# A Mamba block with feed-forward on 8 cores: two weight pieces in flight and another order of steps

### What does this kernel compute?

```python
x = x + layernorm(block(layernorm(x)))   # block: forward and backward mamba, proj, layernorm
x = x + layernorm(ffn(layernorm(x)))     # x: 16 x 256 x 128
# mamba, D_INNER 256, D_STATE 16, time step by time step:
delta = softplus(dt @ dt_w.T + dt_b);  A = -exp(Alog)
dA  = exp(delta * A);  dBu = delta * B * u
h   = dA * h + dBu;    y = sum over states (h * C)
out = (y + u * Dp) * silu(z) @ out_w.T
# ffn, hidden 512:
h = silu(x @ w1.T * s1) * (x @ w2.T * s2)
h = gelu(h @ h1.T * s);  h = gelu(h @ h2.T * s);  out = h @ w3.T * s
```

### Which lines change?

The five lists are replaced. The six feed-forward pieces (w1, w2 of 256 KB, four halves of 512 KB) get two semaphores in turn, and a piece is issued once the piece two before it has landed. They stood in a row behind rep03, with a wait for all six at each of the a and b matmuls; now they are spread over SyncE's list, with one wait ahead of the first such matmul. The longer lists are cut to the parts up to the first units.

```diff
--- before.py
+++ after.py
@@ ORDER @@
 ORDER = {
-    "pe": steps("f0:xT taps f0:in1 f0:in0 f0:in3 f0:in2 f0:bt0 f0:xd0 we f0:dt1 f0:xd1 f0:dt0 f1:xT f0:dt3 f1:in2 f1:in3 "
-                 "f0:dt2 f0:dut0 f1:in0 f1:in1 f0:rep_delta f0:dut1 dbu0 dbu1 f0:z0 f0:z1 f0:z3 dbu2 f0:z2 dbu3 dbu4 f0:bt1 "
-                 "f0:dut2 f1:xd1 dbu5 f1:xd0 f0:dut3 dbu6 f1:dt0 f1:dt3 dbu7 sums0 dbu8 dbu9 f1:dt1 dbu10 sums1 dbu11 dbu12 "
-                 "f1:dt2 dbu13 f1:bt0 dbu14 f1:dut0 sums2 dbu15 f1:dut1 f1:z1 dbu16 f1:bt1 f1:z0 dbu17 dbu18 f1:z3 dbu19 "
-                 "sums3 dbu20 b0:combine dbu21 dbu22 sums4 dbu23 f1:z2 f1:dut2 f1:dut3 dbu24 dbu25 sums5 b0:xT dbu26 b0:a3 "
...
-    "act": steps("tables_exp f0:xT a_exp tables_silu f0:silu_u1 f0:silu_u0 f0:silu_u3 f0:xd0 f0:bt0 f0:silu_u2 "
-                 "tables_softplus f0:sp1 f0:xd1 f0:sp0 f1:xT f0:sp2 f0:sp3 tables_silu f1:silu_u2 tables_exp f0:dut0 decay0 "
-                 "decay1 f0:dut1 decay2 decay3 tables_silu f0:silu_z3 f0:silu_z2 f0:silu_z1 f1:silu_u1 f1:silu_u3 f0:silu_z0 "
-                 "f1:silu_u0 tables_exp decay4 f0:dut2 decay5 f1:xd1 f1:xd0 decay6 f0:dut3 decay7 decay8 decay9 decay10 "
-                 "decay11 decay12 tables_softplus f1:sp0 f1:sp3 f1:sp2 f1:sp1 tables_exp decay13 decay14 f1:dut0 decay15 "
...
-    "dve": steps("f0:stats f0:aggr f0:var f0:norm tap_cols fold f0:conv1 f0:conv0 f0:conv3 f0:conv2 f1:stats f1:aggr f1:var "
-                 "f1:norm d_diag we f0:du1 p12 f1:conv2 f1:conv3 a_neg f1:conv0 f1:conv1 scan0 scan1 scan2 scan3 f0:diag1 "
-                 "scan4 scan5 scan6 scan7 gate0 scan8 scan9 scan10 gate1 scan11 scan12 f1:diag0 scan13 scan14 scan15 scan16 "
-                 "gate2 scan17 scan18 f1:diag1 gate3 f1:du2 scan19 scan20 b0:stats_a b0:aggr_a b0:var_a scan21 scan22 "
...
-    "pool": steps("f0:rstd w3 f1:rstd f0:du0 f0:diag0 f0:du3 f0:du2 prod0 prod1 prod2 prod3 prod4 prod5 prod6 prod7 prod8 "
-                 "prod9 prod10 f1:du0 prod11 prod12 f1:du3 f1:du1 prod13 prod14 prod15 prod16 prod17 prod18 prod19 prod20 "
-                 "b0:rstd_a prod21 prod22 b0:rstd_b b0:rstd_c prod23 prod24 prod25 prod26 prod27 prod28 prod29 prod30 prod31 "
...
-    "sp": steps("affine c00 dstore01 cl00 rep_direct rep01 c01 dstore03 dstore02 cl01 rep02 rep03 ffn0 ffn1 ffn2 ffn3 ffn4 ffn5 "
-                 "c10 c11 cl10 dstore10 dstore12 dstore13 rep10 rep13 dstore11 rep11 rep12 cl11 out0 out1 out2"),
+    "pe": steps("taps f0:xT f0:in1 f0:in0 f0:in2 f0:in3 we f0:xd0 f0:bt0 f0:dt1 f0:xd1 f1:xT f0:dt0 f0:dt2 f1:in2 f1:in3 f0:dt3 "
+                 "f0:rep_delta f1:in1 f1:in0 f0:dut0 f0:z2 dbu0 f0:z3 f0:z0 dbu1 f0:z1 dbu2 f0:dut1 f0:bt1 f1:xd1 dbu3 f1:xd0 dbu4 "
+                 "f0:dut3 dbu5 f1:dt3 f0:dut2 dbu6 dbu7 sums0 dbu8 dbu9 f1:dt1 f1:dt0 f1:dt2 dbu10 sums1 dbu11 dbu12 dbu13 f1:dut0 "
+                 "f1:bt0 dbu14 f1:z0 f1:z1 dbu15 sums2 f1:bt1 f1:dut1 dbu16 dbu17 dbu18 dbu19 sums3 dbu20 b0:combine dbu21 f1:z2 "
+                 "dbu22 dbu23 f1:z3 f1:dut2 sums4 dbu24 f1:dut3 dbu25 dbu26 dbu27 sums5 dbu28 b0:xT b0:a1 b0:a0 b0:a2 dbu29 b0:b1 "
...
+    "act": steps("tables_exp a_exp f0:xT tables_silu f0:silu_u1 f0:silu_u0 f0:xd0 f0:bt0 f0:silu_u3 f0:silu_u2 tables_softplus "
+                 "f0:sp1 f0:xd1 f1:xT f0:sp0 f0:sp2 f0:sp3 tables_exp decay0 decay1 f0:dut0 decay2 tables_silu f1:silu_u3 "
+                 "f1:silu_u1 f0:silu_z3 f1:silu_u0 f0:silu_z0 f0:silu_z2 f1:silu_u2 f0:silu_z1 tables_exp decay3 f0:dut1 f1:xd1 "
+                 "decay4 f1:xd0 decay5 decay6 decay7 decay8 f0:dut3 f0:dut2 decay9 decay10 tables_softplus f1:sp2 f1:sp0 f1:sp3 "
+                 "f1:sp1 tables_exp decay11 decay12 decay13 decay14 f1:dut0 decay15 tables_silu f1:silu_z0 tables_exp decay16 "
+                 "decay17 decay18 decay19 tables_silu f1:silu_z1 f1:dut1 tables_exp decay20 decay21 decay22 decay23 decay24 "
...
+    "dve": steps("f0:stats f0:aggr f0:var f0:norm d_diag a_neg tap_cols f1:stats f0:conv1 f0:conv0 f0:conv3 f0:conv2 f1:aggr "
+                 "f1:var f1:norm p12 fold we f0:du1 f1:conv2 f1:conv3 f1:conv0 f1:conv1 scan0 scan1 scan2 f0:diag1 scan3 scan4 "
+                 "scan5 scan6 scan7 scan8 gate0 scan9 scan10 gate1 scan11 scan12 scan13 scan14 f1:diag0 scan15 scan16 scan17 gate2 "
+                 "f1:du2 scan18 scan19 gate3 f1:diag1 scan20 b0:stats_a b0:aggr_a scan21 b0:var_a scan22 b0:centre b0:affine "
...
+    "pool": steps("f0:rstd f1:rstd f0:du0 f0:diag0 f0:du2 prod0 prod1 prod2 f0:du3 prod3 prod4 prod5 prod6 prod7 prod8 f1:du0 prod9 "
+                 "prod10 prod11 f1:du3 prod12 prod13 f1:du1 prod14 prod15 prod16 prod17 prod18 prod19 prod20 b0:rstd_a prod21 "
+                 "prod22 prod23 b0:rstd_b prod24 b0:rstd_c prod25 prod26 prod27 prod28 prod29 prod30 prod31 prod32 prod33 w3 "
+                 "prod34 prod36 b1:rstd_a prod37 prod38 b1:rstd_b b1:rstd_c b2:rstd_a b2:rstd_b b2:rstd_c b0:rstd_d b1:rstd_d "
...
+    "sp": steps("affine c00 ffn1 cl00 rep_direct dstore03 dstore01 dstore02 rep01 ffn0 rep02 ffn2 c01 c10 rep03 cl01 ffn3 cl10 "
+                 "dstore10 dstore12 dstore11 dstore13 rep10 rep12 rep11 c11 ffn4 cl11 rep13 ffn5 out0 out1 out2"),
...
@@ -312,7 +311,8 @@
         x_in = [sem(f"x_in{s}") for s in range(SEQS)]
         w_alog, w_cols, w_taps, w_in = sem("w_alog"), sem("w_cols"), sem("w_taps"), [sem("w_in0"), sem("w_in1")]
         padded, w_z = sem("padded"), sem("w_z")
-        w_front, w_comb, w_w3, w_affine, w_ffn = (sem(n) for n in ("w_front", "w_comb", "w_w3", "w_affine", "w_ffn"))
+        w_front, w_comb, w_w3, w_affine = (sem(n) for n in ("w_front", "w_comb", "w_w3", "w_affine"))
+        w_ffn = [sem(f"w_ffn_{n}") for n in ("even", "odd")]
         const_ok, zeros_ok, picked, edges_ok = (sem(n) for n in ("const_ok", "zeros_ok", "picked", "edges_ok"))
 
         TAKEN = {(e, k): sem(f"{e}_{k}") for e in ("pe", "act", "dve", "pool") for k in STREAMS + ("setup",)}
@@ -414,12 +414,16 @@
                 elif step[:3] == "ffn":
 
                     piece = int(step[3:])
+                    landed = w_ffn[piece % 2]
+                    if piece >= 2:
+
+                        sp.wait_ge(landed, 16 * (piece // 2))
                     if piece < 2:
-                        load((w1T, w2T)[piece][:, :], w[("w1_t", "w2_t")[piece]], w_ffn)
+                        load((w1T, w2T)[piece][:, :], w[("w1_t", "w2_t")[piece]], landed)
                     else:
                         of, to = (("h1_t", h1T), ("h2_t", h2T))[(piece - 2) // 2]
                         half = slice(HT // 2 * (piece % 2), HT // 2 * (piece % 2 + 1))
-                        load(to[:, half, :], w[of][:, half, :], w_ffn)
+                        load(to[:, half, :], w[of][:, half, :], landed)
                 elif step == "rep_direct":
                     rep_direct()
                 elif step[:3] == "out":
@@ -1016,7 +1020,9 @@
                     pe.wait_ge(gated, (NQ, len(TILES) - 2, len(TILES))[s])
                     i_ = combine(s, [1], False, True) if s == 2 else combine(s, range(NQ), True, True)
                 elif kind in ("a", "b"):
-                    pe.wait_ge(w_ffn, 96)
+                    if step == first_of_ffn:
+                        pe.wait_ge(w_ffn[0], 48)
+                        pe.wait_ge(w_ffn[1], 48)
                     done(pe, "act", f"{st}:xT")
                     if s == 2:
 
@@ -1038,6 +1044,8 @@
                             i_ = mm(o[:, C * i:C * (i + 1)], FA[:, k, 128 * t:128 * (t + 1)], w3T[:, k, :],
                                     start=(k == 0 and i == 0), stop=(k == HT - 1 and i == len(BACKS[s][1]) - 1))
                 i_.then_inc(sem_, 1)
+
+            first_of_ffn = next(s_ for s_ in PE_ORDER if s_[:1] == "b" and s_[3:4] in ("a", "b"))
 
             def warm_up(n):
```

### Where does the old version spend its time?

One profiled execution on the slowest core, in us unless ns is written; L12 is line 12 of the kernel. 1 busy time (PEld: TensorE's weight loads), 2 busy tenths in 40 slices (PEclk: granted clock), 3 DMA queues, 4 the chain that ended last, 5 costly groups with the idle time before them and its releaser, 6 DMA issues. The chain is left out here.

```text
span 174.5 us, 7154 instructions; the slowest of 8 cores (170.1 to 174.5 us)
## 1 busy us (share of the span) xinstructions
PE 149.9 (86%) x3074; PEld 116.3 (67%) x3074; DVE 130.8 (75%) x219; ACT 115.4 (66%) x263; POOL 95.1 (55%) x81
## 2 busy tenths in 40 slices
PE   7839969779839797999985769979999999999990
PEld 7739747567623665675763547655577888999990
DVE  2597499999914899999999998999899755170033
ACT  5425489999963288979959954998976112763440
POOL 6104290595965299999686466999907223010011
PEclk9995899999975999999999956999999999999997
DMA  3671245567995101556700000000000000000001
GB/s 68 123 209 26 67 128 147 144 179 164 186 307 153 44 4 49 172 153 172 198 6 0 4 4 4 4 4 4 6 0 6 0 0 4 0 5 29 0 0 30
DMA packets 7915, 12.21 MB, mean 70 GB/s; under 512 B 2044, under 2 KB 5444, under 8 KB 7884
## 3 DMA queue, kind: packets, MB, share of 16 engines
q1 hardware_dynamic: 7884, 11.76, 26.2%
HBM read 10.25 MB, written 1.25 MB: 66 GB/s over the span
## 5 line engine op out<-in xcount | busy, mean ns | idle before, releaser
L515 POOL TENSOR_TENSOR prod<-prod,c_rep 128x1024 f32<-128x1024 f32 (+1 forms) x38 | 74.1, 1966 | 24.7 <-DVE prod L838 18.3
L838 DVE TENSOR_TENSOR_SCAN prod<-decays,dbu 128x1024 f32<-128x1024 f32 (+1 forms) x32 | 62.8, 2004 | 5.7 <-PE dbu L898 5.5
L631 ACT ACTIVATE decays<-delta_rep,a_rep 128x255 f32<-128x255 f32 (+2 forms) x152 | 56.4, 453 | 16.1 <-issue 14.9
L898 PE MATMUL dbu<-b_on_diagonals,du_t 64*32 64x128 f32 x2048 | 39.2, 281 | 9.7 <-DVE prod L838 6.0
L898 PEld LDWEIGHTS dbu<-b_on_diagonals,du_t 64*32 64x32 f32 x2048 | 29.3, 108 | 21.6 <-issue 10.2
L445 POOL TENSOR_TENSOR rstd<-var_eps,minus_half 128x1 f32<-128x1 f32 (+1 forms) x14 | 8.5, 610 | 36.9 <-DVE var_eps L680 36.8
L539 ACT ACT_TABLE_LOAD x21 | 26.9, 1283 | 1.1 <-PEq L1094 0.7
L915 PE MATMUL y<-prod,fold 128*32 128x256 f32 (+1 forms) x320 | 18.5, 379 | 1.9 <-POOL prod L515 1.9
L915 PEld LDWEIGHTS y<-prod,fold 128*32 128x32 f32 x320 | 9.9, 121 | 8.8 <-issue 3.4
L831 DVE TENSOR_TENSOR_SCAN prod<-decays,state_between_stretches,dbu 128x128 f32<-128x128 f32 x32 | 12.7, 459 | 0.8 <-ACT decays L631 0.6
L664 DVE BATCH_NORM_STATS2 stats<-bank 128x6 f32<-128x128 f32 x7 | 1.9, 289 | 14.9 <-PE bank L1038 14.8
(11 more groups left out here) (110 smaller groups left out, 199.5 us busy)
## 6 DMA issues: line engine op xcount, KB each, us to landing
delta_rep<-delta_rows SPq DMA_DIRECT2D x28, 128.0 KB, 3.0
c_rep<-c_rows SPq DMA_DIRECT2D x16, 128.0 KB, 3.3
h_t<-in_h_t_dram SPq DMA_DIRECT2D x4, 512.0 KB, 9.1
delta_rows<-delta SPq DMA_DIRECT2D x7, 128.0 KB
w_t<-in_w_t_dram SPq DMA_DIRECT2D x3, 256.0 KB, 4.6
x_tok<-in_x_dram SPq DMA_DIRECT2D x2, 128.0 KB, 3.2
in_t<-in_in_t_dram SPq DMA_DIRECT2D x2, 128.0 KB, 3.2
z_t<-in_in_t_dram SPq DMA_DIRECT2D x1, 256.0 KB, 5.5
```

The costliest lines, as they stand in the source:

```text
L515: nc.gpsimd.tensor_tensor(state(u), state(u), CR[:, s, d, :, l:l + n], ALU.mult).then_inc(pool_prod_ready, 1)
L631: i_ = act_fn(DA[:, u % NDA, pitch * k + 1:pitch * k + 1 + hi - lo], delta_, ACT.Exp, scale=AR[:, NR * q + r, k:k + 1])
L838: nc.vector.tensor_tensor_scan(h_, a_, b_, 0.0, ALU.mult, ALU.add).then_inc(scan_done, 1)
L898: i_ = mm(o, DUT[rows, q, g, DW * r:DW * (r + 1)], DG[rows, d, g, j:NS // 2:NJ, :], start=True, stop=True)
```

### What were the times without the change?

| what | number |
| --- | --- |
| time, median of 3 runs (lowest, highest) | 176.75 us (175.87, 177.87) |
| the profiled execution, its own time | 176.28 us |
| its span on the slowest core | 174.5 us |
| spans of cores 0 to 7 | 173.5, 171.9, 174.5, 170.1, 174.2, 173.8, 170.9, 171.0 us |
| busy, core 2 | PE 149.9, DVE 130.8, ACT 115.4, POOL 95.1 us |
| scans of 32 units (L838), mean | 62.8 us busy, 2004 ns |
| table loads of ScalarE (L539) | x21, 1283 ns each |
| issue to landing, median | delta_rep 128 KB 3.0 us, c_rep 128 KB 3.3 us, h_t 512 KB 9.1 us |
| moved by DMA in all | 12.21 MB |

### Faster or slower?

Run time went up by 3.3%.

The changed kernel takes 183.0 us (median of 4 runs, 182.45 to 186.28) against 177.14 us (4 runs, 175.87 to 177.87) for the kernel before: a ratio of 1.0329, 95% interval 1.0238 to 1.0419. It is slower by about 5.8 us.

A forecast was written before the change was run, and what follows sets the result against it. The prediction took VectorE's recurrence scans to set the pace from 30 to 118 us; 4.6 us from the limit and 0.5 us from the front summed to 5.1 us, from 176.75 to 171.7 us, range 168.3 to 175.3 us.

The forecast's parts named there:

- The hole and its origin: TensorE's 3.3 us stop after the feed-forward weight loads at 41 to 45 us, plus half-clock sums, costs VectorE 6.2 us.
- Three quarters of it, 4.6 us, back by the limit: With two weight pieces under way, 4.6 us of VectorE's 6.2 us wait on the slowest core was expected back.
- Half a microsecond from the front: One table load of 1.3 us less ahead of the first decay, counted as 0.5 us since VectorE is busy with convolutions.
- The tail keeps its length: The tail, 37 us of TensorE work without holes, was expected to stay as long as before.
- The strongest way to the other side: Pieces between delta_rep loads make a decay and scan up to 6 us late twice: 180 us; slower by over 1%: 0.09.

### Why was the prediction wrong?

The forecast was 171.7 us, faster by 5.1; measured are 183.0 us, slower by 5.8. The main cause of the measured outcome is the new order on the four compute engines, which the forecast priced at a gain of 0.5 us. With SyncE's new list and the limit of two pieces, but the old order on the compute engines, the kernel took 176.24 us, the same as before (ratio 0.9994, 0.9949 to 1.0039); with the new order as well the ratio is 1.0329, about 6 us more. The new order costs as much where the weights are out of the way: with the pieces behind all other loads the kernel took 178.66 us with it (ratio 1.0091, the limit and SyncE's other new places included) and 170.9 us without (0.9705). The rest of the miss is the 4.6 us expected of the limit, which did not come.

- **The hole and its origin: right.** The reading was that TensorE's stop of 3.3 us near 47 us comes from 2.5 MB of feed-forward weights loaded in one burst, and that stop and half clock cost VectorE 6.2 us on the slowest core. With the six pieces moved behind all other loads, and nothing else changed, the kernel took 170.9 us against 176.4 (ratio 0.9705): 5.2 us by the ratio. The forecast read the stop as instructions that arrive late, and the DMA records bear that out. In 44 to 52 us of the kernel before, core 2, one instruction packet arrives among 610 of data.

```profile
q1 hardware_dynamic: 610, 1.96, 97.7%
q8 instruction: 1, 0.02, 0.7%
```

  (Packets, MB, share of the 16 engines' time.) It is the first on its queue since 39.4 us and runs from 48.27 to 49.20 us; TensorE stops at 47.33 and goes on at 50.63 us, 1.4 us after it. The stop falls at the same matmul of the program on all eight cores, and each of TensorE's 34 stops of 1 us or more without a releaser, after the first 20 us in the traces of both kernels, ends 1.2 to 1.7 us after the end of such a packet. What fills the 1.2 us and more in between, no run shows.

  The Trainium skill, in "Runtime: NRT & Kernel Launch", section Instruction fetch mechanics, says that a sequencer fetches its program in blocks of 16 KiB through a DMA queue of its own and that the cost is "mostly hidden". The blocks agree: 24 packets with 0.39 MB on that queue over the whole span. The hiding does not hold in this stretch: TensorE stands for 3.3 us.

- **Three quarters of it, 4.6 us, back by the limit: this step failed, and it brought nothing.** Two pieces under way are 1 MB, and in the new list a piece of 0.5 MB shares the DMA with the loads of delta and C. In the changed kernel TensorE stops for 3.06 us near 48 us and for another 2.44 near 72 us. With the limit and the new list of loads alone, scan8 started 4.3 us earlier than before, and a stop of 3.03 us came 8 us later; at scan24 0.7 us was left. Where the pieces stand is what counted here: six in a row without a limit, behind the last other load, gave nothing back. The limit with the pieces left in their old place was not run.

- **Half a microsecond from the front: wrong sign.** The table load left out was counted; that the statistics of the second sequence now stand ahead of the first convolution was not. They wait for their input until 9.4 us, the first convolution starts 2.5 us later on the slowest core, and scan0 starts 1.7 us late on the mean core. With that step put back alone, scan0 started 1.1 us earlier and the first convolution at 8.4 us, against 7.3 before. The rest fits a second step of the same kind, which no run took out: on ScalarE the exponential of A stands ahead of the copy that the first projection reads and waits for its input until 7.12 us, so that TensorE starts the projection at 7.5 us and not at 6.6 (mean of the cores).

- **The middle: not priced at all.** Two steps of TensorE for the second sequence, of 1.15 and 1.07 us, stand between the third group of sums (sums2) and the inputs of unit 16 (dbu16), and VectorE waits 4.45 us for these inputs. With the pieces last, taking these two behind dbu17 and the statistics back brought the time from scan15 to scan16 from 4.8 us down to 2.5; before it is 2.2.

- **"The tail keeps its length": wrong.** It is 39.7 us from the end of the last scan, where it was 37.6, on every core; from scan36 on the excess is 1.9 us. The work in all is the same, but more of it is left for TensorE when the scans end: it is busy 34.8 us of the tail, where it was 33.5 (so the old tail was not without holes either), and it stands 0.8 us longer. The first gelu waits for all four groups of matmuls with h1. This part is read from the traces; the run with the old tail on the new front did not isolate it.

- **The strongest way to the other side** was late loads of delta behind the pieces, with 180 us. The direction came true by another way, so that it came near is luck: what came late were the inputs that TensorE makes (dbu), held by its stops and by the steps ahead of them.

The sum on the mean core: 1.7 us at the front, less 0.6 won up to scan15, 3.0 more between scan15 and scan16, less 0.7 up to the end of the last scan, and 2.1 behind it: 5.5, the difference of the spans.

### What carries over to other kernels?

When an engine stops in the middle of a row of like instructions and no other engine releases it, look at what the DMA queues carry then, and first move that transfer to where nothing waits; here that was worth 3.0%, while a cap on what is under way, with the loads spread out, was worth nothing. Each list of an in-order engine is a set of promises on when inputs come: go through a new order step by step for those that now stand ahead of the critical engine's work and wait for something late (a load, a bank that must be full). Where a whole set of lists is replaced, put it in by parts, and time each part.

### What was not expected of the hardware?

- Data transfers can stop TensorE in the middle of a row of like matmuls, because they delay the blocks of its program: near 47 us of the kernel before, for 0.8 to 4.1 us on the eight cores. Behind the long stops the granted clock falls: on core 2 of the kernel before it is 0.50 (1.2 GHz) from 50 to 56 us, and the same 32 matmuls of sums took 3.45 to 3.64 us after the stops shown above and 1.93 us at full clock.
- It does not take weight pieces: in the changed kernel with the pieces last, with none issued yet, loads of delta and C stopped it for 1.81 us on core 0. The Trainium skill, in "DMA: Bandwidth & Descriptors", section Queues, rings and completion order, says that a DMA engine goes round its queues packet by packet; why a 16 KB block of program nevertheless takes microseconds to come, no run here shows.
- The stops differ from core to core for the same program, and so they make the spread: 170.1 to 174.5 us before, 175.2 to 180.7 changed, and 166.4 to 168.6 us in the kernel before with the pieces last, where the stop near 47 us is gone.
